# A mixture-of-experts stage: an expert's 313 slots cut 128+128+64 instead of 3x105, the last piece's second product in two column tiles

## The edit

The pieces become 128, 128 and 64 slots. The third piece's second product no longer fills one bank after the other: its two column halves are two 64-column tiles of TensorE that write partitions 0 to 63 and 64 to 127 of one bank, so that one eviction of 128x512, one gate and one indirect transfer of 128 half rows follow. Its index, gate and padding columns hold the 64 slots twice, and the bias is also loaded with its halves one below the other. The first product takes 314 columns, not 315.

```diff
-SLOT = -(-CAP // 3)
+TAIL = 64
+WT = 2 * P + TAIL
+FW = CAP + CAP % 2
+SLOTS = ((0, P), (P, P), (2 * P, TAIL))
...
-                            ins = pe.matmul(ps[0:SLOT, 0, 4 * c:4 * c + 4], selm[:, t, c * SLOT:(c + 1) * SLOT], tokg[:, t, e, :],
+                            ins = pe.matmul(ps[:, 0, 4 * c:4 * c + 4], selm[:, t, c * P:(c + 1) * P], tokg[:, t, e, :],
...
+                            n = SLOTS[c][1]
+                            ins = pe.transpose(bank16(2 * c + part)[:, k * P:k * P + n],
+                                               gx[0:n, j, c, part * D + k * P:part * D + (k + 1) * P], ident16[0:n, 0:n])
...
-                            ins = pe.matmul(ps[:, 2 + h, 0:3 * SLOT], w1b[:, j, w_, k * H + h * P:k * H + (h + 1) * P],
-                                            tkT[:, j, part, k, :], start=(k == 0 and w_ == 0 and part == 0),
+                            ins = pe.matmul(ps[:, 2 + h, 0:FW], w1b[:, j, w_, k * H + h * P:k * H + (h + 1) * P],
+                                            tkT[:, j, part, k, 0:FW], start=(k == 0 and w_ == 0 and part == 0),
...
-                for c in range(3):
+                terms = [(h, part, w_) for h in range(4) for part, w_ in ((0, 0), (0, 1), (1, 0))]
+
+                def half(h, w_, o):
+                    return w2b[:, j, w_, h * D + o * 512:h * D + (o + 1) * 512]
+
+                for c in range(2):
...
                     for o in range(2):
-                        pe.wait_ge(s_y, 6 * e + 2 * c + o + 1)
-                        for h in range(4):
-                            for part, w_ in ((0, 0), (0, 1), (1, 0)):
-                                ins = pe.matmul(ps[0:SLOT, 6 + o, :], hT[:, part, h, c * SLOT:(c + 1) * SLOT],
-                                                w2b[:, j, w_, h * D + o * 512:h * D + (o + 1) * 512],
-                                                start=(h == 0 and part == 0 and w_ == 0), stop=(h == 3 and part == 1))
+                        pe.wait_ge(s_y, 5 * e + 2 * c + o + 1)
+                        for n, (h, part, w_) in enumerate(terms):
+                            ins = pe.matmul(ps[:, 6 + (j + o) % 2, :], hT[:, part, h, c * P:(c + 1) * P], half(h, w_, o),
+                                            start=(n == 0), stop=(n == len(terms) - 1))
                         ins.then_inc(s_f2, 1)
+                pe.wait_ge(s_y, 5 * e + 5)
+                for n, (h, part, w_) in enumerate(terms):
+                    for o in range(2):
+                        ins = pe.matmul(ps[o * TAIL:(o + 1) * TAIL, 6 + j, :], hT[:, part, h, 2 * P:WT], half(h, w_, o),
+                                        start=(n == 0), stop=(n == len(terms) - 1), skip_group_check=True,
+                                        tile_position=(0, o * TAIL))
+                ins.then_inc(s_f2, 1)
...
-                sp.dma_start(eb2[:, j, :], v.partition_broadcast(SLOT)).then_inc(s_b2[j], 16)
+                sp.dma_start(eb2[:, j, :], v.partition_broadcast(P)).then_inc(s_b2[j], 16)
+                for o in range(2):
+                    sp.dma_start(eb2t[o * TAIL:(o + 1) * TAIL, j, :],
+                                 v[:, o * 512:(o + 1) * 512].partition_broadcast(TAIL)).then_inc(s_b2[j], 16)
...
-                    s.activation(yb[:, c, :], yb[:, c, :], ACT.Copy, scale=sgate[:, j, c:c + 1]).then_inc(s_yg, 1)
+                    s.wait_ge(s_y, 5 * e + min(2 * c + 2, 5) + 2)
+                    w_ = D if c < 2 else 512
+                    s.activation(yb[:, c, 0:w_], yb[:, c, 0:w_], ACT.Copy, scale=sgate[:, j, c:c + 1]).then_inc(s_yg, 1)
...
-                    g.indirect_dma_start(out=out_d[:, :], out_offset=bass.IndirectOffsetOnAxis(ap=sidx[:, j, c:c + 1], axis=0),
-                                         in_=yb[:, c, :], in_offset=None, compute_op=ALU.add).then_inc(s_scat, 16)
+                    g.indirect_dma_start(out=out_d[:, :] if c < 2 else out_d.rearrange("n (o d) -> (n o) d", o=2),
+                                         out_offset=bass.IndirectOffsetOnAxis(ap=sidx[:, j, c:c + 1], axis=0),
+                                         in_=yb[:, c, :] if c < 2 else yb[:, c, 0:512], in_offset=None,
+                                         compute_op=ALU.add).then_inc(s_scat, 16)
...
+                if c == 2:
+                    v.wait_ge(s_f2, 5 * e + 15)
+                    v.scalar_tensor_tensor(yb[:, 2, 0:512], ps[:, 6 + j, :], UNSCALE, eb2t[:, j, :],
+                                           ALU.mult, ALU.add).then_inc(s_y, 1)
+                    return
```

More of the change, by code:

```diff
@@ L50 @@
 CAP = max(1, int(NODES * 2.0 / NE) + 1)
-SLOT = -(-CAP // 3)
+TAIL = 64
+WT = 2 * P + TAIL
+FW = CAP + CAP % 2
+SLOTS = ((0, P), (P, P), (2 * P, TAIL))
+assert 2 * P < CAP <= FW <= WT
 GS = 1024.0
@@ L257, in build @@
         posn = sb("posn", [TP, NT, 8], F32)
-        sidx = sb("sidx", [SLOT, 2, 3], I32)
+        sidx = sb("sidx", [P, 2, 3], I32)
         thr = sb("thr", [TP, 5, 8], I32)
@@ L264, in build @@
         tokg = sb("tokg", [TP, NT, 8, 4], F16)
-        iota3 = sb("iota3", [TP, 3 * SLOT], F16)
-        pads = sb("pads", [SLOT, 3], F32)
+        iota3 = sb("iota3", [TP, 3 * P], F16)
+        pads = sb("pads", [P, 3], F32)
+        side = sb("side", [P, 1], F32)
         eb1 = sb("eb1", [P, 8, 4], F32)
[L268 to L271, removed]
+        lst = sb("lst", [P, 2, 3, 4], F32)
+        idx = sb("idx", [P, 2, 3], I32)
+        gate = sb("gate", [P, 2, 3], F32)
+        sgate = sb("sgate", [P, 2, 3], F32)
         live = sb("live", [TP, 2], F32)
@@ L450, in build @@
         w_st = sb("w_st", [P, 2, 4096], F32)
[L451 to L455, removed]
+        gx = sb("gx", [P, 2, 3, 2 * D], F16)
+        yb = sb("yb", [P, 3, D], F32)
+        tkT = sb("tkT", [P, 2, 2, KT, WT], F16)
+        hb = sb("hb", [P, 4, WT], F32)
+        hT = sb("hT", [P, 2, 4, WT], F16)
         spare = adj[:].rearrange("p t n -> p (t n)")
-        selm = spare[:, 0:NT * 3 * SLOT].rearrange("p (t n) -> p t n", t=NT)
-        eb2 = spare[0:SLOT, 3200:3200 + 4 * D].bitcast(F32).rearrange("p (j n) -> p j n", j=2)
+        selm = spare[:, 0:NT * 3 * P].rearrange("p (t n) -> p t n", t=NT)
+        eb2 = spare[:, NT * 3 * P:NT * 3 * P + 4 * D].bitcast(F32).rearrange("p (j n) -> p j n", j=2)
+        eb2t = spare[:, NT * 3 * P + 4 * D:NT * 3 * P + 6 * D].bitcast(F32).rearrange("p (j n) -> p j n", j=2)
         gE.close()
@@ L646, in _ @@
             link(ins)
-            for c in range(3):
-                link(g.iota(io_i[0:TP, 0:SLOT], [[1, SLOT]], base=c * SLOT + 1, channel_multiplier=0))
-                link(g.tensor_copy(iota3[:, c * SLOT:(c + 1) * SLOT], io_i[0:TP, 0:SLOT]))
-            g.memset(iota3[:, CAP:3 * SLOT], -5.0)
+            link(g.iota(io_i[0:TP, 0:2 * P], [[1, 2 * P]], base=1, channel_multiplier=0))
+            link(g.tensor_copy(iota3[:, 0:2 * P], io_i[0:TP, 0:2 * P]))
+            link(g.iota(io_i[0:TP, 0:P], [[0, 2], [1, TAIL]], base=2 * P + 1, channel_multiplier=0))
+            link(g.tensor_copy(iota3[:, 2 * P:3 * P], io_i[0:TP, 0:P]))
+            for h in range(2):
+                g.memset(iota3[:, CAP + h * TAIL:WT + h * TAIL], -5.0)
             link(g.memset(tri16[:], 1.0))
@@ L655, in _ @@
             link(g.memset(pads[:], 0.0))
[L656 to L659, removed]
+            link(g.memset(side[:], 0.0))
+            link(g.memset(side[TAIL:P], 1.0))
+            for h in range(2):
+                rows_ = slice(h * TAIL, (h + 1) * TAIL)
+                link(g.iota(io_i[rows_, 0:1], [[1, 1]], base=NODES - (CAP - 2 * P), channel_multiplier=1))
+                link(g.tensor_copy(pads[rows_, 2:3], io_i[rows_, 0:1]))
+                link(g.affine_select(out=pads[rows_, 2:3], in_=pads[rows_, 2:3], compare_op=ALU.is_ge, fill=0.0,
+                                     base=-(CAP - 2 * P), pattern=[[1, 1]], channel_multiplier=1))
             link(g.memset(live[:], 1.0))
@@ L843, in gather @@
                 g.sem_inc(s_tick, 1)
-                for c in range(3):
-                    g.indirect_dma_start(out=gx[:, j, c, :], out_offset=None, in_=h_d[:, :],
-                                         in_offset=bass.IndirectOffsetOnAxis(ap=idx[:, j, c:c + 1], axis=0)).then_inc(s_gx[j][c], 16)
+                for c, (_, n) in enumerate(SLOTS):
+                    g.indirect_dma_start(out=gx[0:n, j, c, :], out_offset=None, in_=h_d[:, :],
+                                         in_offset=bass.IndirectOffsetOnAxis(ap=idx[0:n, j, c:c + 1], axis=0)).then_inc(s_gx[j][c], 16)
             def scatter(i, j):
@@ L1052, in sp_body @@
                 weights(*n, 0)
-                sp.wait_ge(s_y, 6 * (2 * i + j) + 2)
+                sp.wait_ge(s_y, 5 * (2 * i + j) + 2)
                 biases(*n)
@@ L1458, in lists @@
                     for t in range(NT):
-                        ins = pe.matmul(ps[0:SLOT, 0, 4 * c:4 * c + 4], selm[:, t, c * SLOT:(c + 1) * SLOT],
```

(53 more changed lines are left out.)

## What the kernel has to compute

```python
capacity = max(1, int(Sz * CAP_FACTOR / E) + 1)          # Sz = 1250, factor 2.0, E = 8: 313
scores = jax.nn.softmax(jnp.einsum('bsd,ed->bse', x, router_w), axis=-1)
gate_vals, sel_idx = jax.lax.top_k(jnp.swapaxes(scores, 1, 2), capacity)
tokens = x[b_idx, sel_idx]                                # 313 x 1024 for an expert
h = jnp.einsum('becd,edh->bech', tokens, w1) + b1[None, :, None, :]     # 1024 -> 512
h = jax.nn.gelu(h, approximate=False)
y = jnp.einsum('bech,ehd->becd', h, w2) + b2[None, :, None, :]          # 512 -> 1024
out = jnp.zeros_like(x).at[b_idx, sel_idx].add(y * gate_vals[..., None])
```

## Where the time went without the edit

| what | value |
|---|---|
| time, median of 3 runs | 1561.44 us |
| span of the profiled execution | 1557.6 us |
| TensorE busy over the span, matmuls | 1487.3 us (95%) |
| VectorE, ScalarE, GpSimd busy over the span | 913.1, 592.1, 385.2 us |
| granted TensorE clock, mean over the span | 0.990 of full speed |
| expert period 1323.70 to 1355.96 us: TensorE busy | 32.26 of 32.26 us |
| same period: VectorE, ScalarE, GpSimd busy | 19.12, 16.60, 10.80 us |
| same period: busy share of the DMA engines | 0.79 at 225 GB/s |

### Its profile

How to read it: one execution, slowest core, us unless ns; L and a number is a source line. 1 busy time by engine, 2 the same in 40 slices (tenths; PEclk the granted TensorE clock), 3 DMA queues, 4 the chain that set the end, 5 groups by cost and what they waited for, 6 DMA issues and landing times.

```text
span 1557.6 us, 29976 instructions
## 1 busy us (share of the span) xinstructions
PE 1487.3 (95%) x9131; PEld 801.5 (51%) x9131; DVE 913.1 (59%) x2038; ACT 592.1 (38%) x803; POOL 385.2 (25%) x395
## 2 busy tenths in 40 slices
PE   6799999999999999999999999999999979999996
PEld 5344454545445554444644444455445546666664
DVE  7888889686878887451442232333265675665552
ACT  4677757364435553220112230001121215555441
POOL 5444320202201110001873003600022212322322
PEclk9999999999999999999999999999999989999998
DMA  6000010000343433222322113420133346778752
GB/s 257 21 22 16 14 41 14 27 0 27 105 157 112 151 124 117 96 81 73 116 82 68 40 54 122 162 95 0 32 119 132 138 163 197 214 239 248 200 141 45
DMA packets 55686, 158.19 MB, mean 102 GB/s; under 512 B 6980, under 2 KB 8467, under 8 KB 55608
## 3 DMA queue, kind: packets, MB, share of 16 engines
q1 hardware_dynamic: 43704, 115.57, 20.9%
q0 software_dynamic: 11904, 41.62, 10.9%
HBM read 115.39 MB, written 41.78 MB: 101 GB/s over the span
## 4 chain that ended last, share of the span: by engine, by line
PE 72%; DVE 14%; issue 6%; ACT 3%; POOL 2%; DVEq 1%; DMA 1%; ACTq 0%; SPq 0%; POOLq 0%
PE ps L1280 26%; PE ps L1352 11%; PE ps L1504 8%; PE ps L1488 7%; PE ps L1171 3%; PE ps L1173 3%; PE ps L1172 3%; PE ps L1099 2%; PE ps L589 2%; DVE bstat L544 1%; PE ps L1476 1%; ACT th L1578 1%; PE ps L1200 1%; DVE wa L1913 1%; PE ps L1163 1%
## 5 line engine op out<-in xcount | busy, mean ns | idle before, releaser
L1280 PE MATMUL ps<-wa,tb 128*128 128x512 f16 x960 | 210.1, 379 | 4.3 <-issue 4.1
L1352 PE MATMUL ps<-adj,nm 128*128 128x384 f16 (+2 forms) x960 | 169.6, 340 | 1.6 <-DVEq L2280 1.6
L1171 PE MATMUL ps<-gp,hop 128*128 (+1 forms) x400 | 151.6, 379 | 0.9 <-DVE gn L2029 0.9
L1280 PEld LDWEIGHTS ps<-wa,tb 128*128 (+1 forms) x960 | 92.9, 98 | 114.4 <-issue 5.4
L1172 PE MATMUL ps<-gp,hop 128*128 (+1 forms) x400 | 151.6, 379 | 0.0
L1173 PE MATMUL ps<-gp,hop 128*128 (+1 forms) x400 | 151.6, 379 | 0.0
L1352 PEld LDWEIGHTS ps<-adj,nm 128*128 x960 | 93.9, 98 | 77.2 <-issue 2.1
L1504 PE MATMUL ps<-wa,hT 128*105 128x512 f16 x576 | 126.8, 379 | 1.7 <-issue 1.7
L1698 ACT ACTIVATE tb<-cx 128x384 f32 (+1 forms) x48 | 26.8, 559 | 259.1 <-DVE cx L2270 259.1
L1280 PE MATMUL ps<-wa,hop 128*128 128x512 f16 x480 | 105.3, 379 | 2.5 <-DVEq L2208 2.5
L1488 PE MATMUL ps<-tkT,wb 128*128 128x315 f16 x768 | 105.2, 298 | 1.2 <-ACT tkT L1759 1.2
(11 more groups left out here) (394 smaller groups left out, 2466.1 us busy)
## 6 DMA issues: line engine op xcount, KB each, us to landing
w_st<-in_ew SPq DMA_DIRECT2D x16, 2048.0 KB, 10.4
self_d<-cr SPq DMA_DIRECT2D x20, 512.0 KB, 2.9
cr<-self_d SPq DMA_DIRECT2D x20, 512.0 KB, 4.4
stage<-in_wn POOLq DMA_DIRECT2D x16, 512.0 KB, 4.0
x_d<-cr SPq DMA_DIRECT2D x10, 512.0 KB, 4.0
cx<-x_d SPq DMA_DIRECT2D x10, 512.0 KB, 3.5
cr<-x_d SPq DMA_DIRECT2D x10, 512.0 KB, 4.3
out<-cr SPq DMA_DIRECT2D x10, 512.0 KB, 2.7
```

The costliest lines, as they stand in the source:

```text
L1171: pe.matmul(acc, wh, gh, start=(s_ == 0), stop=False, skip_group_check=True)
L1280: ins = pe.matmul(ps[:, b + c, :], lhs(part, k), w[:, w_, k, c * 512:(c + 1) * 512], start=(k == 0 and part == 0 and w_ == 0), stop=(last ...
L1352: ins = pe.matmul(ps[:, 6 + j, 0:n], nm[:, part, s_, bass.ds(f * P, P)], adj[:, s_, t0 * TP:t0 * TP + n], start=first, stop=(s_ == NT - 1 ...
```

## Timing with the edit

The edit saved 1.6% of the run time.

The changed kernel took 1534.22 us (median of 4 runs, 1533.58 to 1536.89), the kernel before 1561.01 us beside it (4 runs, 1558.67 to 1561.79). The ratio is 0.9836, with a 95% interval of 0.9822 to 0.9851: 23 to 28 us less. The profiled execution has a span of 1532.0 us, against 1557.6.

The account below looks back on a forecast made before the run. The prediction took TensorE to bound the expert stage. Gains of 20 us (second product), 2 (lists) and 1 (end), less 1.5 of costs, made about 21.5 us less: 1540 us, range 1533 to 1552.

Parts of the forecast that it names:

- TensorE sets the end of the expert stage: Expert stage: TensorE's pieces follow without a gap, 32.3 us for an expert; VectorE, ScalarE and the transfers work beside it.
- A pair of matmuls in two tiles takes 222 ns: Second product's last 24 matmuls as 12 pairs: 2.7 us, not 5.18; 2.5 us less per expert, 20 us over eight.
- The lists gain 0.35 us each: List products, bounded by weight loads: 128-wide loads at 97 ns against 128 ns save 0.35 us on each of six, 2 us.
- The first product and the transposes stay: Expert stage: the first product loses one column, the transposes keep their total, so both stay, at 12.99 and 2.24 us.
- The end gains 1 us: Kernel's end: the shorter last gate and scatter give perhaps 1 us.
- Costs of 1.5 us: Wider comparisons ahead of the first two lists cost 0.5 us; denser transfers, with biases sent twice, perhaps 1 us.
- Tiles one after the other with exposed weight loads: Last 24 second-product matmuls: some 260 ns each, 1 us more per expert, about 1568 us; chance of slower 0.03.

## Looking back

### Why the prediction was right, and which of its terms were not

The main cause: in the second product of an expert's last 64 slots, two column tiles of TensorE run side by side, so that 24 matmuls take 2.71 us and not the 5.2 us of one third of the product before. With the same 24 matmuls in one tile the tail took 5.30 us and the kernel 1556.1 us, beside 1534.2 as changed; with one half of them left out it took 2.71 us as well and the kernel 1535.7. Of the 25.6 us between the profiled executions the second product gives 19.2, the lists (short products that gather the node numbers of a later expert, for six of the eight experts between the second product's pieces) 4.3 and the end of the kernel 1.0; 1.1 us is chance variation ahead of the expert stage.

The forecast was 1540 us (1533 to 1552); 1534.2 lies near its lower end. By its points:

- TensorE sets the end of the expert stage, so that time taken from it is time taken from the kernel: right. After the change its pieces still follow without a gap, 29.19 us for an expert in the middle and not 32.26. The one gap, 1.68 us ahead of the last expert's second product, is there before and after, so it costs the difference nothing.
- A pair of matmuls in two tiles takes 222 ns, the tail 2.7 us, 20 us gained over eight experts: right. The tail took 2.71 us, 226 ns a pair; 5.20 us less 2.71 is 2.49 us. The first full piece became 0.11 us longer, so that the second product as a whole gained 2.39 us an expert, 19.2 us. An earlier stage of the kernel before was the right evidence: its trace has eighty matmuls of 256 and 384 columns, spread over four column tiles, in 3.36 us (the chain's row counts 51 of them), and at the second product's rate they would take 10.8 us one by one.
- The lists gain 0.35 us each, 2 us, as their weight loads become 128 wide: mis-sized, the largest miss. They went from 1.44 to 0.73 us, 4.3 us over six. The mechanism was the weight load, as forecast: in the kernel before, with only the load made 128 wide, the lists took 0.73 us and the kernel 1554.9 beside 1560.4. The mistake was to scale by the recorded durations of loads, 97 ns against 128 ns, a factor of 0.76; what counts is the time from one product to the next, and that halved from 48 to 24 ns.
- The first product and the transposes stay: nearly. -0.08 and +0.12 us an expert about cancel over the stage.
- The end gains 1 us by a shorter last gate and scatter: right (11.4 to 10.4 us from the last matmul to the end). The last gate went from 1.16 to 0.72 us and the last scatter starts 2.29 us behind the last matmul and not 2.75; from its start to the end are 8.1 us and not 8.7. A still shorter gate would bring no more than some 0.06 us, for until then GpSimd is at the second piece's scatter.
- Costs of 1.5 us, wider comparisons ahead of the first two lists and denser transfers: they did not appear in the time. The comparisons did get longer, 321 ns on the mean and not 299, but from the marks of the chosen nodes, where the lists' work begins, to the first product the chain takes 17.98 us after and 18.02 before; the transfers rose to a share of 0.85 and no transfer ended a wait on the chain.
- Tiles one after the other with exposed weight loads, some 260 ns a matmul, the way to a slower kernel: it did not happen. Forced, with one tile, the tail costs 20.7 us over the stage; even then the 24 matmuls took 221 ns each, beside the 216 ns of a full piece's, so no load stood exposed. No row showed the 260 ns.

Lists and costs account for about half of the gap: 2.3 us more from the lists and 1.5 us of costs that were not there, less 0.8 us that the second product gave short of 20, are 3.0 of the 5.8 us between 1540 and 1534.2. The profiled executions differ by 1.1 us already before the expert stage, which is chance variation from run to run; the remaining 1.7 us no term explains, and the spread of the medians is of that size.

On the loads, the Trainium skill, "TensorE: Matmul & The Clock Gate", section "Weight-path perf modes — Fast Weight Load (FWL) and DoubleRow", says that fast weight load is on when there are 128 weight columns of a type that is not 32-bit float. The traces agree: 24 ns a list product at 128 columns, 57 ns at 127, 48 ns at 105. On the tiles, the Trainium skill, "TensorEngine Tiling (Array Packing)", section "Theoretical Speedup", gives up to 2x for a dimension of 64 or less; the traces agree with 5.30 / 2.71 = 1.96.

### What to carry to other kernels

Where the stationary operand's last piece has 64 columns and the moving data falls into two halves, put the halves in two column tiles and issue them in turn, pair by pair: on a chain that TensorE fills, the second half cost nothing here (2.71 us with it and without it), and issued one half after the other it cost 1.75 us. Cut the other pieces at 128 columns, for short products that wait on their weight loads ran at 24 ns each with 128 columns, 57 with 127 and 48 with 105. Size such a gain by the time from one product to the next in the chain of waits, not by the recorded duration of a load.

### What the runs showed of the hardware that was not expected

- Two tiles overlap even when the halves are issued one after the other: 4.46 us where 24 matmuls in one tile took 5.30. About the handover up to eight matmuls touch half a microsecond, four elsewhere, as they would if the second tile's first matmuls begin while the first tile's last are still running.
- Runs of matmuls whose tile shape differs from that of their neighbours take some 0.1 us more than runs of the same columns elsewhere: twelve matmuls alone in a 64-column tile take 2.71 us where twelve of a full piece take 2.60 (half of 5.20), 24 in that tile take 5.30 where a full piece takes 5.20, and the second product's first part, which now follows transposes of 64 rows, takes 5.29 us, the next one 5.20. What that time is was not tried. It fits what the Trainium skill, "TensorEngine Tiling (Array Packing)", section "Key Properties", says, that a change of tiling mode drains TensorE.
- A 64-column load is recorded with 110 ns, longer than a 128-column one with 98 ns; beside 512 moving columns neither shows on the chain.
- A load of one column less than 128 made a short product slower than a much narrower one: 57 ns with 127 columns, 48 with 105, or 0.45 and 0.46 ns a column, beside 24 ns and 0.19 ns a column with 128.
